# Loading the latents into the residual's buffer and adding the output bias by a matrix product

### What does this kernel compute?

```python
x = x + xattn(_layernorm(x), ctx_1024, ...)      # 4 sequences of 512 latents, 1024 context tokens, width 256
x = x + ffn(_layernorm(x), ...)                  # 8 experts, the best two of each token

# inside xattn: 16 heads of 64
lat = layernorm(latents, ln_l_w, ln_l_b);  ctx = layernorm(context, ln_c_w, ln_c_b)
q, (k, v) = lat @ Wq, split(ctx @ Wkv)
attn = softmax(clip(q k^T * 64**-0.5, -11, 11))
return (attn @ v) @ Wo + bo
```

### What was edited?

The latents' view `x_in` goes. A function `x_of(b)` names the part of `x1` that belongs to sequence `b`, and the loads, the statistics and the norms use it. GpSimd's addition goes, with its semaphore; the sync queue no longer waits for it or for the norms before it asks for the next latents, and VectorE's `output` waits for the norms instead. The bias is split on the chip: ScalarE makes its high part, times 16, in all partitions of `bo_parts`; VectorE makes the low part in the scratch space `bo_low` and copies it over the lower half of the partitions. A constant `bo_share` holds 2/128 everywhere, so that its product with `bo_parts` is the bias, times 16, in every row. TensorE makes this product first in each part 0 of the output projection.

```diff
-    ctx_in, x_in, lat = tokens[:, 0:ST], tokens[:, ST:ST + NT], tokens[:, ST + NT:ST + 2 * NT]
+    ctx_in, lat = tokens[:, 0:ST], tokens[:, ST:ST + NT]
+
+    def x_of(b):
+        return x1[:, b * NT:(b + 1) * NT, :]
...
+    bo_parts, bo_share = sb("bo_parts", [P, D], F16), sb("bo_share", [P, P], F16)
+    bo_low = T["xf"][:, 0, 0:P].bitcast(F16)
...
-        sp.dma_start(x_in, x_v[0]).then_inc(x_loaded, 16)
+        sp.dma_start(x_of(0), x_v[0]).then_inc(x_loaded, 16)
...
             if b < LAST:
                 sp.dma_start(ctx_in, ctx_v[b + 1]).then_inc(ctx_loaded, 16)
-            sp.wait_ge(residual_done, b + 1)
-            sp.wait_ge(lat_normed, b + 1)
             if b < LAST:
-                sp.dma_start(x_in, x_v[b + 1]).then_inc(x_loaded, 16)
+                sp.dma_start(x_of(b + 1), x_v[b + 1]).then_inc(x_loaded, 16)
...
-        def residual(b):
-            pool.wait_ge(x_loaded, b * 16 + 16)
-            pool.wait_ge(bo_in, 16)
-            pool.tensor_tensor(x1[:, b * NT:(b + 1) * NT, :], x_in,
-                               bo_all[:].unsqueeze(1).broadcast_to([P, NT, D]), ALU.add).then_inc(residual_done, 1)
...
-        residual(0)
         for b in range(B):
             if b < LAST:
-                residual(b + 1)
                 latents_root(b + 1)
...
         hi(1)
+        act.wait_ge(bo_in, 16)
+        act.activation(bo_parts[:], bo_all[:], ACT.Copy, scale=W_SCALE).then_inc(bo_hi_done, 1)
...
         dve.memset(blank[:], 0.0).then_inc(consts, 1)
+        dve.memset(bo_share[:], 2 / P)
...
         def output(b, part, q):
 
             dve.wait_ge(y_ready, out_no(b, part, q) + 1)
-            dve.wait_ge(residual_done, b + 1)
+            dve.wait_ge(lat_normed, b + 1)
...
                         lo(u + LEAD + 1)
+                    if u == 4:
+                        dve.wait_ge(bo_hi_done, 1)
+                        lo_of(bo_low, bo_all[:], bo_parts[:], W_SCALE).then_inc(bo_lo_done, 1)
+                        dve.wait_ge(bo_lo_done, 1)
+                        dve.tensor_copy(bo_parts[P // 2:, :], bo_low[P // 2:, :]).then_inc(bo_done, 1)
...
             out = ps[:, bank_of("out", b, part, q)]
+            if part == 0:
+                pe.wait_ge(bo_done, 1)
+                for i in range(2):
+                    pe.matmul(out[:, i * D:(i + 1) * D], bo_share[:], bo_parts[:], start=i == 0, stop=False,
+                              skip_group_check=True)
             for i in range(2):
                 n = 2 * q + i
                 for j in js:
                     for term in range(3):
                         ins = pe.matmul(out[:, i * D:(i + 1) * D], attn_t[:, (0, 1, 0)[term], j, n * P:(n + 1) * P],
-                                        (wo_hi, wo_hi, wo_lo)[term][:, j], start=i == 0 and j == js[0] and term == 0,
+                                        (wo_hi, wo_hi, wo_lo)[term][:, j],
+                                        start=part > 0 and i == 0 and j == js[0] and term == 0,
                                         stop=j == js[-1] and term == 2, skip_group_check=True)
```

More of the change, by code:

```diff
@@ L207, in attention_part @@
     rows_cleared = [sem(f"rows_cleared{b}") for b in range(B)]
-    bo_in, wg_in = sem("bo_in"), sem("wg_in")
+    bo_in, wg_in, bo_hi_done, bo_lo_done, bo_done = sem("bo_in"), sem("wg_in"), sem("bo_hi_done"), sem("bo_lo_done"), sem("bo_done")
     ident_done, pool_chain = sem("ident_done"), sem("pool_chain")
@@ L212, in attention_part @@
     ctx_stats_done, ctx_moments, ctx_root_done = sem("ctx_stats_done"), sem("ctx_moments"), sem("ctx_root_done")
-    residual_done, lat_normed, ctx_normed = sem("residual_done"), sem("lat_normed"), sem("ctx_normed")
+    lat_normed, ctx_normed = sem("lat_normed"), sem("ctx_normed")
     turned, affine_done, hi_copied, split_done = sem("turned"), sem("affine_done"), sem("hi_copied"), sem("split_done")
@@ L440, in latent_norm @@
                 act.wait_ge(x_root_done, b + 1)
-            ins = act.activation(lat[:, t, :], x_in[:, t, :], ACT.Identity, bias=x_shift[:, t:t + 1],
+            ins = act.activation(lat[:, t, :], x_of(b)[:, t], ACT.Identity, bias=x_shift[:, t:t + 1],
                                  scale=x_twice[:, t:t + 1])
@@ L576, in x_stat @@
                 dve.wait_ge(x_loaded, b * 16 + 16)
-            dve.bn_stats(x_stats[:, t, :], x_in[:, t, :]).then_inc(x_stats_done, 1)
+            dve.bn_stats(x_stats[:, t, :], x_of(b)[:, t]).then_inc(x_stats_done, 1)
         def x_moment(b):
```

### What did one profiled run look like?

One profiled execution on the slowest core, in us unless ns is written; L12 is line 12 of the kernel. 1 busy time (PEld: TensorE's weight loads), 2 busy tenths in 40 slices (PEclk: granted clock), 3 DMA queues, 4 the chain that ended last, 5 costly groups with the idle time before them and its releaser, 6 DMA issues.

```text
span 1054.2 us, 32610 instructions
## 1 busy us (share of the span) xinstructions
PE 928.2 (88%) x13103; PEld 657.2 (62%) x13103; DVE 902.8 (86%) x1622; ACT 804.9 (76%) x1276; POOL 173.0 (16%) x167
## 2 busy tenths in 40 slices
PE   1788999999899999989999999999525999999993
PEld 1365666767566766656776666766424777777772
DVE  5799999999999999999999999999866966666662
ACT  2688998889788898888889889888536866666661
POOL 4020000012200004220000410000241232323231
PEclk9999999999999999999999999999756999999997
DMA  7800000080000027000003700002574422222224
GB/s 263 230 2 2 2 2 2 18 211 22 2 2 2 2 79 191 22 1 2 2 3 114 176 22 2 3 2 81 182 265 155 94 46 45 49 46 49 48 38 100
DMA packets 52432, 67.99 MB, mean 64 GB/s; under 512 B 3336, under 2 KB 48256, under 8 KB 52128
## 3 DMA queue, kind: packets, MB, share of 16 engines
q1 hardware_dynamic: 44608, 56.12, 18.1%
q0 software_dynamic: 7232, 9.60, 5.6%
q10 hardware_dynamic: 448, 0.19, 0.1%
HBM read 35.90 MB, written 32.10 MB: 64 GB/s over the span
## 4 chain that ended last, share of the span: by engine, by line
DVE 44%; PE 37%; ACT 8%; issue 5%; POOL 2%; DMA 2%; ACTq 0%; SPq 0%; DVEq 0%; POOLq 0%
DVE space L637 18%; DVE space L632 8%; DVE w L572 6%; PE ps L1378 6%; PE ps L965 4%; ACT space L484 4%; PE ps L1369 3%; PE ps L1371 3%; PE ps L1370 3%; PE ps L923 3%; PE ps L1380 3%; PE ps L1023 2%; PE ps L929 2%; POOL rows_by_expert L404 2%; DVE space L645 2%
## 5 line engine op out<-in xcount | busy, mean ns | idle before, releaser
L637 DVE SCALAR_TENSOR_TENSOR space<-space 128x1024 f16<-128x1024 f16 x256 | 315.2, 1233 | 12.9 <-ACT space L484 12.4
L484 ACT ACTIVATE space<-space 128x1024 f16<-128x1024 f32 x256 | 267.7, 1055 | 71.3 <-DVE space L632 70.5
L477 ACT ACTIVATE space<-ps 128x1024 f32<-128x1024 f32 x256 | 247.6, 1022 | 17.9 <-PE ps L965 17.6
L982 PE MATMUL ps<-w,space 128*128 128x65 f16 x2048 | 201.7, 195 | 6.0 <-DVE space L637 6.0
L984 PE MATMUL ps<-w,space 128*128 128x64 f16 x2048 | 201.7, 193 | 0.0
L986 PE MATMUL ps<-spare,space 128*128 128x65 f16 x2048 | 201.3, 194 | 0.0
L982 PEld LDWEIGHTS ps<-w,space 128*128 128x128 f16 x2048 | 187.8, 98 | 12.8 <-DVE space L637 7.4
L965 PE MATMUL ps<-w 64*128 64x512 f16 x1536 | 190.6, 382 | 0.5 <-ACT space L477 0.5
L984 PEld LDWEIGHTS ps<-w,space 128*128 128x128 f16 x2048 | 187.3, 99 | 4.6
L986 PEld LDWEIGHTS ps<-spare,space 128*128 128x128 f16 x2048 | 187.4, 98 | 0.0
L632 DVE TENSOR_SCALAR space<-space 128x1024 f32<-128x1024 f32 x256 | 166.1, 687 | 5.1 <-ACT space L477 4.4
(11 more groups left out here) (179 smaller groups left out, 1472.4 us busy)
## 6 DMA issues: line engine op xcount, KB each, us to landing
rows_by_expert<-blank SPq DMA_DIRECT2D x32, 530.0 KB, 12.2
w_even<-in_L_ffn_fc_w SPq DMA_DIRECT2D x12, 512.0 KB, 4.4
w_odd<-in_L_ffn_fc_w SPq DMA_DIRECT2D x12, 512.0 KB, 5.3
xf<-rows_by_expert SPq DMA_DIRECT2D x39, 132.5 KB
w_even<-in_ctx SPq DMA_DIRECT2D x4, 1024.0 KB, 6.3
space<-in_L_ffn_fc_w SPq DMA_DIRECT2D x8, 512.0 KB, 10.1
w_even<-in_x SPq DMA_DIRECT2D x4, 512.0 KB, 7.1
space<-in_L_xattn_Wkv SPq DMA_DIRECT2D x2, 1024.0 KB, 13.1
```

The source lines that it names most:

```text
L477: act.activation(expo[:, u % E_RING], ps[:, bank:bank + 2, :].rearrange("p a b -> p (a b)"), ACT.Exp, scale=DH ** -0.5, bias=math.log(LO_S ...
L484: act.activation(p_hi[:, u % P_RING], expo[:, u % E_RING], ACT.Copy, scale=1 / LO_SCALE).then_inc(hi_done, 1)
L637: dve.scalar_tensor_tensor(out=p_lo[:, u % P_RING], in0=p_hi[:, u % P_RING], scalar=-LO_SCALE, in1=expo[:, u % E_RING], op0=ALU.mult, op1= ...
L982: pe.matmul(o_ps(h, n, OW), p_hi[:, slot, w], vals[:, parity, st, h, 0:OW], start=st == 0 and n == 0, stop=False, skip_group_check=True)
```

### How long did it take before?

| | |
|---|---|
| median of 3 runs | 1053.04 us (1052.84 to 1053.23) |
| the profiled execution, its own time | 1056.3 us |
| its span | 1054.2 us |
| mean granted clock of TensorE | 0.962 |
| TensorE busy | 928.2 us, 88% of the span |
| VectorE busy | 902.8 us, 86% |
| ScalarE busy | 804.9 us, 76% |
| GpSimd busy | 173.0 us, 16% |

### Did it help?

Change in run time: -0.32%.

The changed kernel takes 1051.29 us in the median of 15 runs (1050.22 to 1052.10), the kernel before 1053.35 us in the median of 15 runs beside it (1052.80 to 1056.15). The ratio on record is 0.9968, with a 95% interval of 0.9960 to 0.9975: faster by 0.32%, 2.6 to 4.2 us. The two medians lie only 2.06 us apart: of the kernel before, eight times lie between 1052.80 and 1053.35 and seven between 1054.19 and 1056.15, so its median is the top of the lower group. The measured time lies 1.9 us above the forecast; the range of 1047.5 to 1052.0 holds it, the narrower one of the mechanism alone (1048.6 to 1050.3) does not. The profiled execution of the changed kernel took 1051.92 us, its span is 1050.1 us.

The account below looks back on a forecast made before the run. VectorE and TensorE were taken to share the path (44% and 37% of the span). Stalls −5.66, products +1.31, VectorE's parts +0.50, ScalarE's +0.25 gave −3.6 us from 1053.04: 1049.4 us, range 1047.5 to 1052.0.

Parts of the forecast that it names:

- the narrower one of the mechanism alone: The forecast's own range for the whole kernel, 1048.6 to 1050.3 us, given a chance of 0.64.
- The stalls: VectorE held beside GpSimd's first, third and fourth additions (norms, then low parts); removing them gains 2.00, 1.62 and 2.04 us.
- The row and the rule: Norms' 1.26 ns per element and the skill's one-input rule against the addition as cause; the instruction's end speaks for it.
- the first stall: First context norm, 2.40 us instead of 0.40 beside the first addition; rival: another cause, it stays, 1051.4 us, chance 0.07.
- The products: Bias products on TensorE in the output projection: six of eight groups on the chain, 0.22 us each, cost +1.31 us.
- The upper bound of 0.3 us for eight waits: TensorE's waits for the finished bias before each product group: met long before, at most 0.3 us for eight.
- The bias's parts: Low part and copy on VectorE in the fifth unit, +0.50 us; high part on ScalarE before the loop's first exponentials, +0.25.
- the pause ahead of the reciprocal: VectorE waits for TensorE before the reciprocal at 70.73 us; this hides 0.08 of the parts' 0.58 us.
- The sum: Whole kernel: −5.66 + 1.31 + 0.50 + 0.25 = −3.6 us, giving 1049.4 us.
- The clock: Two falls to half clock in the attention, behind the gate's narrow products, some 1.7 us each, taken as present in each run.
- both rivals: Clock falls in the attention: one less, 1047.7 us, chance 0.09; one more in such a stretch, 1051.1 us, chance 0.04.
- The other side: No stall is the addition's but the latents' transfers'; only costs remain, 1055.1 to 1056.3 us, slower, chance 0.05.

Follow-up runs that it names:

- e5: The kernel before, profiled again without any edit, the first of its two further profiles; span 1051.7 us.
- e10: The changed kernel, profiled again without any edit to look at the clock alone; span 1049.2 us.
- e2: The changed kernel without the sixteen bias products, the bias's parts still made; median 1049.55 us, ratio to the kernel before 0.9950.
- e4: The changed kernel with the bias products moved to part 1 of the output projection for the first three sequences; 1049.86 us, ratio to the kernel before 0.9953.
- e9: The changed kernel, profiled again without any edit to look at the clock alone; span 1048.2 us.

### Why was the prediction right, and where it wasn't?

*The stalls.* Forecast 2.00, 1.62 and 2.04 us, together 5.66; found 1.99, 1.62 and 1.97, together 5.58. That they were the additions' was inferred from where the long instructions ended; the doubled addition and the moved one show it. Comparing one stage with itself a sequence earlier or later priced the stalls to 0.07 us.

*The row and the rule.* The rate was a poor witness against the first stall: seven norms in 2.26 us may contain a fixed share for each, which no run measures, so 1.26 ns per element says little about the mode in which they ran. The doubled addition holds the clips too, which read one input and run at 0.63 ns per element, while the statistics beside the moved one, also with one input, are not held. What the Trainium skill says (SBUF — State Buffer, Who interferes with whom), that one input alone is not enough to be held and that a mode with both ports is, fits these rows if the norms ran in such a mode; no row here shows in which they did.

*The products.* Forecast +1.31 us, found +0.87. The step that failed is the count of six groups, taken from the chain of one profile. It took a group on the chain for a group that costs its whole length. At the first group of the second and third sequences the chain runs along TensorE in that profile, and it does so in the changed kernel, and without the products; yet 22.12 us pass there with and without them, with VectorE busy for 21.89 of 22.10. The falls of the clock some 20 us ahead of these groups were not what put TensorE on the chain, for it is the same where no fall came (the third sequence of e5, the changed kernel's first profile). In e10, behind its one fall, the stretch of the first group does take 22.32 for 22.11 us; it is one execution, and part of the fall's own cost may lie in it. Why 0.22 of the 0.44 us finds room in a sequence from the second on, and none in the first, is not shown. The upper bound of 0.3 us for eight waits rests on no row; where a group costs nothing, its wait cost nothing either.

*The bias's parts.* On VectorE forecast +0.50, found +0.71 at the place and +0.54 at the 40th unit. The 0.58 us for the two instructions was short: they take 0.71, 0.45 for the low part and 0.26 for the copy, from start to start. That the pause ahead of the reciprocal hides a part was right, and with 0.16 us it hides more than the 0.08 forecast. The pause was not a matter of the clock: the reciprocal comes as early behind the low part in the executions with the parts in the loop that have a fall there (e2, e4, e9, e10) as in those without. So the two errors, +0.13 and −0.08, nearly cancel. On ScalarE forecast +0.25, found +0.11.

*The sum.* Forecast −3.6; from the stretches −5.58 + 0.87 + 0.54 + 0.11 = −4.1 us without any fall of the clock. The measured ratios of the changed kernel are −0.32% and −0.44%, −3.4 and −4.6 us, on either side of it. That the two profiled spans differ by 4.1 us too is chance: they differ by 5.62 up to the last clips and by −1.5 behind them. The forecast had no term for what comes behind the attention (0.9 us in the mean) nor for the fall in the prologue (0.5 to 0.7). With them an estimate from these profiles is −4.1 + 0.9 + 0.5 to 0.7, some −2.6 us, against an execution of the kernel before without falls in the attention, and 1.3 to 1.6 us more for each fall that it has. The medians differ by 2.06. So the stalls were right and the size of the gain near, but the time of 1051.29 us is in the range by the width that the rivals gave it.

*The clock.* This part was wrong. The three runs of before within 0.39 us were taken for a proof that both falls are there in each execution, though the profiled execution, in which they were seen, took 1056.3 us, 3.3 us more than the median of those three; with 15 runs the times of the kernel before reach from 1052.80 to 1056.15, and its three profiles show two, one and two falls in the two places. What the Trainium skill says of the monitor (TensorE: Matmul & The Clock Gate, Part 1), that the place of a change of the clock varies from run to run, agrees with these profiles. Without the addition the falls in the attention are rare, and the changed kernel has one in the prologue in all five of its profiles; so both rivals came in part, falls that are missing and one more, the latter at another place than the one named.

*The other side.* That the stalls stay and only the costs remain was given 0.05; the doubled addition rules it out.

### What carries over to other kernels?

An addition of 2.4 us on an engine with 16% of busy time can cost the bound engine most of its length, 1.6 to 2.0 us here: look beside every elementwise instruction of GpSimd for a VectorE instruction that is longer than its sisters, and price it by how much later the same step comes than in a repetition without the neighbour. A chain that runs along an engine does not yet say that work added there costs its whole length: of six groups on the chain four counted. Price added work by distances between repeated steps rather than by spans or by the chain, and look for falls of the granted clock in the stage first. What replaces such an addition should be put where the engines that make it already wait; here 0.7 us of preparation fitted into a wait in the prologue.

### What was not expected of the hardware?

The clock's falls differ between executions of one kernel, and their frequency differed between kernels whose TensorE work at the place is the same: eight in ten places with the addition against one in eighteen without it, 1.3 to 1.6 us each. And the holding between GpSimd and VectorE works in both directions: additions of 2.4 us took 2.9 to 3.3 us when VectorE had a low part at work as they began.
